# A graph attention layer on eight cores: load order and the order of tasks on each engine

**Trace summary.** One profiled execution on the slowest core, in us unless ns is written; L12 is line 12 of the kernel. 1 busy time (PEld: TensorE's weight loads), 2 busy tenths in 40 slices (PEclk: granted clock), 3 DMA queues, 4 the chain that ended last, 5 costly groups with the idle time before them and its releaser, 6 DMA issues.

```text
span 220.4 us, 2716 instructions; the slowest of 8 cores (208.0 to 220.4 us)
## 1 busy us (share of the span) xinstructions
PE 121.2 (55%) x768; PEld 78.4 (36%) x768; DVE 105.3 (48%) x548; ACT 59.6 (27%) x166; POOL 85.5 (39%) x111
## 2 busy tenths in 40 slices
PE   0000496600996452499397608967998654285700
PEld 0000352200772120294193304833757234184600
DVE  0000079999008322725969920507765793772030
ACT  5200000000261100420369107113445442364500
POOL 8910000000003887357150770273178587850110
PEclk9999999555559655579969985999999999659985
DMA  5989999995406999993599906510999920100010
GB/s 148 276 291 345 331 330 333 358 348 193 153 37 184 307 293 324 347 345 127 176 317 376 332 10 214 194 30 23 303 338 313 391 73 2 46 29 0 28 33 3
DMA packets 10583, 45.75 MB, mean 208 GB/s; under 512 B 2959, under 2 KB 4753, under 8 KB 5568
## 3 DMA queue, kind: packets, MB, share of 16 engines
q1 hardware_dynamic: 6048, 42.08, 56.0%
q0 software_dynamic: 2816, 1.98, 3.9%
q10 hardware_dynamic: 1696, 1.44, 2.4%
HBM read 50.07 MB, written 1.08 MB: 232 GB/s over the span
## 4 chain that ended last, share of the span: by engine, by line
PE 24%; DVE 21%; DMA 18%; issue 13%; another core or an unknown queue 8%; POOL 7%; ACT 4%; ACTq 1%; POOLq 0%; DVEq 0%
DMA W_sb<-W 11%; DVE prod L578 11%; PE agg_ps L397 9%; DMA ADJ<-adj 8%; POOL GATH L1108 5%; PE pk L382 4%; PE turned L436 3%; PE wide L485 2%; PE misc L346 2%; POOL rstd L1120 1%; DVE cells L796 1%; PE h_ps L406 1%; DVE places L603 1%; PE wide L449 1%
## 5 line engine op out<-in xcount | busy, mean ns | idle before, releaser
L1108 POOL DMA_INDIRECT GATH<-x,ids x58 | 61.0, 1052 | 17.8 <-issue 17.7
L382 PE MATMUL pk<-ADJ,D 128*128 128x512 fp8e4 x128 | 39.4, 445 | 18.5 <-DMA ADJ<-adj 13.1
L1098 POOL TENSOR_TENSOR pool_gate<-pool_zero 128x1 f32<-128x1 f32 x9 | 1.7, 192 | 83.1 <-DVE pens L624 82.5
L397 PE MATMUL agg_ps<-diag,GATH 128*128 128x128 f32 x232 | 32.4, 307 | 0.0
L397 PEld LDWEIGHTS agg_ps<-diag,GATH 128*128 128x128 f32 x232 | 32.0, 225 | 0.0
L578 DVE CUSTOM_DVE_ANT_0 prod<-GATH,wa 128x256 f32<-128x256 f32 x58 | 21.4, 423 | 14.1 <-DMA GATH<-x,ids 8.2
L382 PEld LDWEIGHTS pk<-ADJ,D 128*128 128x128 bf16 x128 | 12.4, 106 | 39.1 <-DMA ADJ<-adj 15.4
L578 DVE CUSTOM_DVE_ANT_0 prod<-X,wa 128x256 f32<-128x256 f32 x72 | 25.0, 418 | 0.0
L939 ACT ACTIVATE diag<-ident,expd 128x128 f32<-128x128 f32 x66 | 20.2, 388 | 0.3
L346 PE MATMUL misc<-Z,a 128*128 128x256 f32 x8 | 3.6, 624 | 25.3 <-DMA W_sb<-W 25.3
L485 PE MATMUL wide<-X,Z 128*32 128x256 f32 x128 | 10.7, 444 | 9.8 <-ACT Z L1000 6.7
(11 more groups left out here) (148 smaller groups left out, 175.0 us busy)
## 6 DMA issues: line engine op xcount, KB each, us to landing
ADJ<-adj SPq DMA_DIRECT2D x31, 1024.0 KB
X<-x SPq DMA_DIRECT2D x8, 1024.0 KB, 20.5
ADJ<-adj SPq DMA_DIRECT2D x2, 512.0 KB
GATH<-x,ids POOLq DMA_INDIRECT x58, 7.0
out<-Y ACTq DMA_DIRECT2D x7, 128.0 KB
Z<-W_T ACTq DMA_DIRECT2D x1, 256.0 KB, 12.5
W_sb<-W ACTq DMA_DIRECT2D x1, 256.0 KB, 23.4
out<-Y SPq DMA_DIRECT2D x1, 128.0 KB
```

Of the source, the lines that this page charges most:

```text
L382: done = nc.tensor.matmul(pk[t % 2][:], D16[:, k, :], low_bytes[:, 4 * b * BW:4 * (b + 1) * BW:4], start=(k == 0), stop=(k == BLOCKS - 1))
L397: done = nc.tensor.matmul(agg_ps[:, c * P:(c + 1) * P], rows, diag[:, k, :], start=(k == 0 and c == 0), stop=(k == KS[t] and c == C - 1))
L1108: pool.indirect_dma_start(out=GATH[:, r, k * D:(k + 1) * D], out_offset=None, in_=x, in_offset=bass.IndirectOffsetOnAxis(ap=ids[:, r, k:k ...
```

**Timings so far.**

| | before |
|---|---|
| time, median of 3 runs | 222.31 us (221.34 to 235.95) |
| time of the profiled execution | 222.22 us |
| its span, slowest core (core 1) | 220.4 us |
| spans of the eight cores | 208.0 to 220.4 us |
| busy: TensorE, VectorE, ScalarE, GpSimd | 121.2, 105.3, 59.6, 85.5 us |
| bytes moved by DMA | 45.75 MB, mean 208 GB/s |

**Task.**

```python
def _L0_gnn_ref(adjacency, features, W, attn):      # features = x, 8192 x 256
    h = features @ W                                # W 256 x 256
    a1 = attn[:OUT_F, 0]
    a2 = attn[OUT_F:, 0]
    s1 = h @ a1
    s2 = h @ a2
    e = jax.nn.leaky_relu(s1[:, None] + s2[None, :], negative_slope=ALPHA)
    e = jnp.where(adjacency > 0, e, NEG_BIG)        # 8192 x 8192, int32, sparse
    attention = jax.nn.softmax(e, axis=1)
    h_prime = attention @ h
    return jax.nn.elu(h_prime)

x = _layernorm(x + _L0_gnn_ref(adj, x, L0_gnn_W, L0_gnn_attn), axis=-1)
```

**Patch.** The queue of SyncE loads the transposed W and the attention vector first, then tile 0's adjacency, then X chunks and adjacency quarters in turn, and W after quarter 9. The lags in steps are replaced by a table for each kind of task, which holds planned moments; every engine runs through 664 moments and issues what is due at each. Tasks are made smaller: the 72 dots of X come in 16 groups of four rows, the dots of gathered rows and the gathers in two halves of a tile, the parts of the dense path in halves or quarters. The sums over X that make the mean no longer all come ahead of the first pack. The mean's slot is added last in the aggregation. The flags of heavy rows are computed for tiles 0 and 1 at once, and for the other six at once. The diff, cut to its core (the tables of the dense path and the calls of it are left out):

```diff
+        X_AFTER = (3, 4, 5, 6, 7, 8, 9, 10)
+        W_AFTER = 9
+        AGG_AT = (277, 337, 456, 505, 530, 560, 593, 624)
+        COPY_AGG_AT = (296, 393, 475, 522, 548, 578, 609, 639)
...
+        COUNT_AT = 592
...
+        DOT_X_AT = (87, 97, 112, 117, 136, 142, 161, 199, 214, 219, 229, 235, 240, 245, 267, 290)
+        ELU_AT = (320, 395, 477, 532, 580, 596, 630, 641)
+        EXP_AT = (209, 303, 423, 457, 487, 550, 585, 616)
...
+        GATHER_AT = ((135, 192, 313, 363, 414, 475, 522, 571), (158, 215, 341, 391, 436, 495, 544, 591))
...
+        LOGITS_AT = (205, 286, 390, 439, 491, 534, 581, 616)
...
+        MEAN_AT = (87, 112, 153, 178, 186, 228, 236, 267)
...
+        MEAN_SUM_AT = 275
+        NEAR_AT = ((166, 250, 350, 423, 479, 494, 538, 594), (192, 280, 374, 427, 484, 518, 575, 606))
+        NORM_AT = (342, 454, 545, 572, 613, 633, 649, 663)
+        NOTE_AT = (172, 197, 356, 389, 421, 483, 532, 585)
+        NOTE_LEFT_AT = 587
...
+        PACK_AT = (37, 50, 91, 116, 121, 125, 149, 174, 215, 223, 255, 296, 314, 327, 332, 355,
+                   378, 383, 387, 392, 436, 441, 447, 451, 475, 483, 488, 500, 521, 547, 551, 556)
...
+        PROJECT_AT = (301, 405, 479, 526, 577, 585, 611, 641)
...
+        RESIDUAL_AT = (324, 414, 525, 548, 599, 620, 635, 651)
...
+        SCAN_AT = (122, 174, 296, 361, 394, 465, 503, 555)
...
+        STD_AT = (336, 431, 540, 566, 608, 628, 643, 659)
...
+        WEIGHTS_AT = (274, 305, 425, 499, 524, 555, 587, 622)
+        WORDS_AT = (129, 186, 350, 417, 451, 496, 552, 575)
+        STEPS = 664
...
         @block.sync
         def _(sp):
-            for c in range(CHUNKS):
-                sp.dma_start(X[:, U * c:U * (c + 1), :], x_chunks[c]).then_inc(x_loaded[c], 16)
+            sp.dma_start(W_T_sb, W_T.rearrange("(c p) d -> p c d", p=P)).then_inc(params_loaded, 16)
+            sp.dma_start(a12[:], attn).then_inc(params_loaded, 16)
             for q in range(Q):
                 if q >= ADJ_RING:
                     sp.wait_ge(packed, q - ADJ_RING + 1)
@@ -331,6 +381,10 @@
                     sp.dma_start(ADJ[:, q % ADJ_RING, 0:half], adj[q, :, 0:half])\
                         .then_inc(adj_loaded[q % ADJ_RING], 16)
                     sp.dma_start(ADJ[:, q % ADJ_RING, half:], adj[q, :, half:]).then_inc(last_loaded, 16)
+                for c in due(X_AFTER, q):
+                    sp.dma_start(X[:, U * c:U * (c + 1), :], x_chunks[c]).then_inc(x_loaded[c], 16)
+                if q == W_AFTER:
+                    sp.dma_start(W_sb[:], W.rearrange("(c p) d -> p c d", p=P)).then_inc(w_loaded, 16)
...
             def aggregate(t):
 
-                if t == 0:
-                    pe.wait_ge(mean_copied, 1)
-                else:
+                if t >= 1:
                     pe.wait_ge(agg_copied, t)
-                for k in range(1 + KS[t]):
-                    pe.wait_ge(diag_ready, slots(t) + k + 1)
+                for k in (*range(1, 1 + KS[t]), 0):
+                    pe.wait_ge(diag_ready, slots(t) + (k if k else 1 + KS[t]))
+                    if t == 0 and k == 0:
+                        pe.wait_ge(mean_copied, 1)
                     for c in range(C):
                         at = (k - 1) * D + c * P
                         rows = GATH[:, t % GATH_RING, at:at + P] if k else mean_x[:, c * P:(c + 1) * P]
                         done = nc.tensor.matmul(agg_ps[:, c * P:(c + 1) * P], rows, diag[:, k, :],
-                                                start=(k == 0 and c == 0), stop=(k == KS[t] and c == C - 1))
+                                                start=(k == 1 and c == 0), stop=(k == 0 and c == C - 1))
                 done.then_inc(agg_ready, 1)
...
-            for c in range(CHUNKS):
-                add_to_mean(c)
             for s in range(STEPS):
-                if s < Q:
-                    pack(s)
+                for q in due(PACK_AT, s):
+                    pack(q)
+                for c in due(MEAN_AT, s):
+                    add_to_mean(c)
                 if s == MEAN_SUM_AT:
                     sum_mean()
+                for t in due(AGG_AT, s):
+                    aggregate(t)
+                for t in due(PROJECT_AT, s):
+                    project(t)
                 if s == S2_TURN_AT:
                     turn_s2()
-                if s == S2_SPREAD_AT:
-                    spread_s2()
-                for t in tile_at(s, AGG_LAG):
-                    aggregate(t)
-                for t in tile_at(s, PROJECT_LAG):
-                    project(t)
-                if s == Q + 2:
+                for n in due(S2_SPREAD_AT, s):
+                    spread_s2(n)
...
+                if s == COUNT_AT:
                     count_left()
...
-            dots_made = [0]
-
-            def dot(rows, a, to):
-
-                n = dots_made[0]
-                dots_made[0] += 1
+            def dot(rows, a, to, products, dots, n):
+
                 if n >= 2:
                     dve.wait_ge(dots, n - 1)
-                dve.tensor_tensor_reduce(prod[:, n % 2, :], rows, wa[:, a, :], 1.0, 0.0, ALU.mult, ALU.add, to)\
+                dve.tensor_tensor_reduce(products[:, n % 2, :], rows, wa[:, a, :], 1.0, 0.0, ALU.mult, ALU.add, to)\
                     .then_inc(dots, 1)
+
+            def dot_x(h):
+
+                c, first = h * DOT_ROWS // U, h * DOT_ROWS
+                dve.wait_ge(x_loaded[c], 16)
+                for j in range(first, first + DOT_ROWS):
+                    if j < T:
+                        dot(X[:, j, :], 0, row_info[:, j, 2:3], prod, x_dots, 2 * j)
+                        dot(X[:, j, :], 1, S2[:, j:j + 1], prod, x_dots, 2 * j + 1)
+                    else:
+                        dot(X[:, j, :], 1, S2[:, j:j + 1], prod, x_dots, T + j)
 
...
-            for c in range(CHUNKS):
-                dve.wait_ge(x_loaded[c], 16)
-                for u in range(U):
-                    j = U * c + u
-                    dot(X[:, j, :], 1, S2[:, j:j + 1])
-                    if c == 0:
-                        dot(X[:, j, :], 0, row_info[:, u, 2:3])
...
+            def note_heavy(first, end, n):
+
+                dve.wait_ge(words_copied, end)
+                dve.wait_ge(found_steps, FOUNDS * end)
+                dve.tensor_tensor(missed[:, first:end], word_sum[:, first:end], found_sum[:, first:end], ALU.not_equal)\
                     .then_inc(heavy_steps, 1)
-                dve.wait_ge(heavy_steps, n + 4)
-                dve.scalar_tensor_tensor(out=heavy[:, t:t + 1], in0=n_found[:], scalar=float(KS[t]), in1=missed[:],
-                                         op0=ALU.is_gt, op1=ALU.max).then_inc(heavy_steps, 1)
+                dve.tensor_tensor(over[:, first:end], n_found[:, first:end], slots_of[:, first:end], ALU.is_gt)\
+                    .then_inc(heavy_steps, 1)
+                dve.wait_ge(heavy_steps, HEAVY * n + 2)
+                dve.tensor_tensor(heavy[:, first:end], over[:, first:end], missed[:, first:end], ALU.max)\
+                    .then_inc(heavy_steps, 1)
+
+            def dot_near(t, ks):
+                r = t % GATH_RING
+                if t >= 1 and ks[0] == 0:
+                    dve.wait_ge(logit_steps, LOGITS * t)
+                for k in ks:
+                    dve.wait_ge(gathered[r][k], 16 * sum(KS[i] > k for i in range(r, t + 1, GATH_RING)))
+                    dot(GATH[:, r, k * D:(k + 1) * D], 1, s2_near[:, k:k + 1], near_prod, near_dots,
+                        sum(KS[:t]) + k)
 
             def soft_logits(t):
                 b, r = t % 2, t % GATH_RING
-                if t >= 1:
-                    dve.wait_ge(logit_steps, LOGITS * t)
                 if t >= 2:
                     dve.wait_ge(exp_ready, t - 1)
-                for k in range(KS[t]):
-                    dve.wait_ge(gathered[r][k], 16 * sum(KS[i] > k for i in range(r, t + 1, GATH_RING)))
-                    dot(GATH[:, r, k * D:(k + 1) * D], 1, s2_near[:, k:k + 1])
-                dve.wait_ge(dots, OWN_DOTS + sum(KS[:t + 1]))
+                dve.wait_ge(near_dots, sum(KS[:t + 1]))
+                if t == 0:
+                    dve.wait_ge(x_dots, 2 * T)
...
+                for h in due(DOT_X_AT, s):
+                    dot_x(h)
+                for t in due(SCAN_AT, s):
                     scan(t)
-                    note_heavy(t)
-                if s == MID:
-                    dve.wait_ge(heavy_steps, HEAVY * MID_TILES)
+                for t in due(NOTE_AT, s):
+                    note_found(t)
+                for t in due(NEAR_AT[0], s):
+                    dot_near(t, range(0, KS[t] // 2))
+                for t in due(NEAR_AT[1], s):
+                    dot_near(t, range(KS[t] // 2, KS[t]))
+                for t in due(LOGITS_AT, s):
+                    soft_logits(t)
+                for t in due(INVERT_AT, s):
+                    invert_den(t)
+                for t in due(RESIDUAL_AT, s):
+                    residual(t)
...
```

(156 more changed lines are left out.)

195 lines of the change are left out of this document (96 added, 99 removed).

**Estimate beforehand.** Neither an engine nor memory binds throughout: 124 us of loads, a few at the front and some 17 of stops put the last pack near 144; tail 38 makes 182, plus 2 gives 184 us, 80% between 171 and 202.

**Effect.** The edit saved 12.0% of the run time.

| | before | after |
|---|---|---|
| time, median | 222.75 us (221.34 to 235.95) | 197.46 us (194.75 to 199.9) |
| ratio, 95% interval | | 0.880 [0.867, 0.893] |
| profiled execution, its span | 222.22, 220.4 us (core 1) | 198.39, 196.6 us (core 0) |
| spans of the eight cores | 208.0 to 220.4 us | 184.6 to 196.6 us |

The median before includes one more execution than the 222.31 us above. The change is faster by about 25 us. The ratio is taken from the fast executions alone, so it is not the quotient of the medians.

A forecast was written before the change was run, and what follows sets the result against it.

The forecast's parts named there:

- The stream was stopped by packs: Load queue waits 93.7 us for pack matmuls to free adjacency-ring slots; last pack to come near 144 us instead of 172.
- The parameters at the front: Parameters queue behind the X chunks, W lands at about 25 us, and TensorE and VectorE start only after it.
- The tail: From the last tile's scan (173.14) to the span's end, 47.3 us; about 9 us should go, leaving 38.
- the predicted span of 182 us: Whole kernel: last pack near 144 us plus a tail of 38 us; the time 2 us over it.
- its strongest rival: Fixed orders: an early-placed task waiting for a late gather holds packs, the ring stops; about 229 us; slower given 0.07.

**Why the time fell, and where the prediction was right and wrong.**

**The main cause.** The kernel became faster because the packs of the first tile, which free slots for the load stream, and its scan come earlier: the first scan starts at 33.3 us instead of 66.2, and the last pack at 152.5 us instead of 179.0. Before, TensorE stood 11.32 us for the 72 dots of X, which started only after W had landed at about 25 us, and packs of tile 0 stood behind that wait. Two steps bring the first scan forward.

The first step takes this wait away. With the tables, the smaller tasks and a first matmul that waits for W_T and the attention vector alone (X loaded first and the parameters on ScalarE's queue, as before the change) the kernel took 209.99 us against 222.52, ratio 0.948 [0.937, 0.959], and the first scan starts at 45.7 us. Which of the three gives how much was not separated. The second step is the load order. With it as well, but the parameters still on ScalarE's queue, the kernel took 198.38 us, ratio 0.889 [0.878, 0.899], against 197.46 and 0.880 [0.867, 0.893] for the whole change: tile 0's adjacency ahead of X brings the first scan to 33.9 us. So about 12.5 us belong to the first step and about 11 to the load order, in this sequence and on the slowest core. Whether the load order would give anything under the old steps was not run.

The rule of the Trainium skill for kernels with several regimes ("Perfetto Trace Analysis", section "Optimization Strategy") is that interleaving them may help beside tuning each. This case agrees, as far as the order of the loads goes: under the same tables, with the X chunks put back ahead of all adjacency, the kernel took 208.73 us, with the chunks in turn 197.46.

**The stream was stopped by packs: right, and of the right size.** The prediction said that the load queue's waits for pack matmuls, 93.7 us, could shrink, and that the last pack would come 28 us earlier. All waits for a slot fell from 120.3 to 88.6 us on the slowest cores, and from 126.5 to 130.6 us on cores 4 to 7 to 96.2 to 99.5. The last pack came 26.5 us earlier (179.0 to 152.5 us). The moments themselves were some 8 us too early (172 and 144 in the prediction): before, because the scan that it counted from was the seventh of eight; after, because of a stop on the slowest core that the last section shows. On cores 4 to 7 the last pack came at 141.2 to 145.6 us. The sum of the waits is not the length of the stops, though: on core 7 the queue waited 96.2 us while the rate stayed at 276 GB/s or more from about 9 to 138 us.

**The parameters at the front: real in the old order, worth nothing in the new one.** The prediction counted W's landing at about 25 us among the waits that would go. They did not stand behind the X chunks in one queue, as it put it, but on ScalarE's queue beside them. With the parameters first as the only change to the kernel before, it took 213.24 us against 221.8, the median of four executions of which the two shortest took 208.21 and 210.71. But under the tables and the new load order it made no difference that can be measured whether they came first or on ScalarE's queue (197.46 and 198.38 us): the first pack then waits till 19.7 us instead of 10.3, and the first scan starts at 33.9 instead of 33.3. Parameters first and the tables each remove much the same wait, that of the first scan: either alone brings it to 46 to 49 us and the last pack to 165 to 167 us. Their gains do not add up: with both, and X first, the kernel took 208.73 us, which is no better than with one of them. What each is worth also depends on the core. With the parameters first alone the spans of cores 0 to 3 fell from a median of 207.0 to 192.1 us, more than the slowest core gained; with the tables and the shorter first wait alone, those of cores 4 to 7 of another chip fell from 206.0 to 201.2 us, less than it gained.

In the old order W_T, 256 KB, took 12.5 us from issue to landing on ScalarE's queue beside the X chunks; issued ahead of everything on SyncE's it took 2.9 us. The Trainium skill says that transfers of all issuing engines run on the same 16 DMA engines and interleave ("DMA: Bandwidth & Descriptors", section "Issuing engines are not separate DMA queues"), and these two numbers agree: a queue of its own did not take the load out of the way of the others.

**The tail: this is the step that failed.** The prediction took the stretch from a scan at 173.14 us to the end, 47.3 us, for the tail behind the last tile, and let 9 us of it go, to 38. But 173.14 was the scan of tile 6; tile 7's started at 181.0 us. From the end of the last pack the tail was 220.4 - 179.4 = 41.0 us. After the change it is 196.6 - 152.9 = 43.7 us: it grew by 2.7 us where 9 were to go. Against the predicted span of 182 us the measured 196.6 is 14.6 us longer, 152.9 - 144 = 8.9 us from the last pack and 43.7 - 38 = 5.7 us from the tail. The 8.9 us are those of the slowest core: in the same execution the last pack came 7 to 11 us earlier on cores 2 and 4 to 7, and the tail from the start of that pack was 42.6 to 46.1 us there, against 44.1 on the slowest core. The predicted 184 us was 13.5 us under the median, inside the range of 171 to 202.

Of the tail, one part fell as foreseen: from the last scan to the end it went from 39.4 to 33.7 us, and TensorE goes from the count of left rows (172.02 us) straight on to tile 6's sum (172.14 us), where 4.4 us had lain between the two before (189.36 and 193.74). The other part was new. VectorE reaches the last scan 10.4 us after the last pack starts (2.0 us before), because its table places dots of gathered rows of tiles 5 and 6 ahead of the last two scans, and it stands idle for 11.2 us before the first of them; in the chain of waits a gather's landing ends this (timeline of VectorE after the change; start us, us, engine line op out<-in, idle before):

```profile
150.79 0.43 DVE L631 CUSTOM_DVE_ANT_0 near_prod<-GATH,wa 128x256 f32<-128x256 f32 x1 [11.17 <-issue]
...
162.89 0.70 DVE L657 MAX8 vals<-pk 128x8 f32<-128x512 f32 x1
```

This is the danger that the prediction gave as its strongest rival (a task placed early that waits for a late gather holds what stands behind it), in a small form: it held VectorE's scans and not the loads, the last of which was issued at 139.48 us, before VectorE fell idle at 139.62. That the dots' place holds the last scan is shown by a run: with the last two scans moved ahead of them, the last scan of the slowest core starts 0.4 us after its last pack. But this could hardly be bought back. With the dense rows' store later, GpSimd's 8.65 us of waiting for a tile's store went away and the kernel took 197.87 us, no change. With the last two scans moved forward in VectorE's table as well, the last scan came at 156.1 us instead of 162.0 and the kernel took 195.39 us, ratio 0.872 [0.861, 0.883], about 1% less than the whole change and inside its interval; GpSimd, behind a wait of 3.35 us for another tile's variance, reached the last tile's gathers only 3.6 us earlier. Which order of GpSimd would let the earlier scans count was not tried.

**What to carry to other kernels.**

Where engines run fixed orders, find the first task that waits for something it does not need: here the first tile's packs and scan stood behind 72 dots, and of the 33 us by which it moved, 26.5 us were left at the last pack. Two repairs of the same wait do not add: price them alone and together before they go into one sum. A queue's waits, added up, are not the time for which the stream stands; look at the rate. Where the slowest core is the metric, look at the other cores too before a gain is put down to a part of a change: parameters first alone gave 8.6 us in the time and 15 us on four cores. Before a tail is measured, count the instances of the line (the eighth of eight scans, not the last one that the chain shows), and see which engine has the late one.

**What was not expected.**

On some cores ScalarE waits for TensorE well after TensorE's matmuls have ended in the records. After the change, on core 0, four projection matmuls start at 106.15 us and take 1.13 us, but the activation that reads them starts at 114.47 (timeline; start us, us, engine line op out<-in, idle before):

```profile
106.15 1.13 PE L462 MATMUL h_ps<-W_sb,aggT 128*128 128x256 f32 x4
...
114.47 0.47 ACT L1039 ACTIVATE E<-h_ps,rden 128x256 f32<-128x256 f32 x1 [8.37 <-remote]
```

On core 7 the same two follow each other within 0.04 us:

```profile
105.20 1.13 PE L462 MATMUL h_ps<-W_sb,aggT 128*128 128x256 f32 x4
...
106.37 0.48 ACT L1039 ACTIVATE E<-h_ps,rden 128x256 f32<-128x256 f32 x1 [1.37 <-PE h_ps L462]
```

In this execution the gap between the end of the matmuls and the activation is 5.1 to 7.2 us on cores 0, 1 and 3, whose spans are 194.5 to 196.6 us; core 2, with 1.9 us, has 187.9, and cores 4 to 7, on the other half of the chip, have 184.6 to 191.7. On core 0 the stop of the stream at 118 to 128 us stands behind this wait. Matmuls that need what ScalarE writes behind that activation start late, the next pack stands behind them, and the queue's one wait of 20.1 us ends behind that pack, at 124.72 us. Core 0:

```profile
115.84 5.47 PE L541 MATMUL wide<-X,Z 128*32 128x256 f32 x64 [7.37 <-ACT Z L1082]
121.25 1.07 PE L436 MATMUL pk<-ADJ,D 128*128 128x512 fp8e4 x4
```

Core 7:

```profile
107.75 3.66 PE L541 MATMUL wide<-X,Z 128*32 128x256 f32 x64 [0.23 <-ACT Z L1082]
111.35 1.08 PE L436 MATMUL pk<-ADJ,D 128*128 128x512 fp8e4 x4
```

The projections ahead of them are 0.95 us apart on the two cores, these packs 9.9 us, and the last packs 11.3 us (152.5 and 141.2 us). In each of the eight kernels profiled here the slowest core is one with such waits of ScalarE, so they are part of the time that is measured. They stand in the trace of before too, on cores 0 to 3, so they do not explain the change. What holds the activation back is not settled: the trace names no releaser, and no kernel was run to separate it.
